# Gathering edge tiles once into a ring that items address by register, in a four-layer graph network

**Trace summary.** How to read it: one execution, slowest core, us unless ns; L and a number is a source line. 1 busy time by engine, 2 the same in 40 slices (tenths; PEclk the granted TensorE clock), 3 DMA queues, 4 the chain that set the end, 5 groups by cost and what they waited for, 6 DMA issues and landing times. The chain is left out here.

```text
span 1890.3 us, 37031 instructions
## 1 busy us (share of the span) xinstructions
PE 1422.7 (75%) x8212; PEld 953.0 (50%) x8212; DVE 1390.9 (74%) x3708; ACT 755.8 (40%) x2366; POOL 1038.6 (55%) x1187
## 2 busy tenths in 40 slices
PE   1755528757777777777772788999999999999887
PEld 1645417533333333333341445667767767777642
DVE  4878877846555555555584765699999999999967
ACT  0422208631111111121161652465655566556555
POOL 3255500047777777777705505677777777777400
PEclk9555555878677777777786898999999999999995
DMA  4667710157777777777724325466667667666522
GB/s 106 188 173 192 191 35 8 54 173 224 224 225 223 224 220 217 216 232 217 213 77 78 98 68 160 123 189 195 192 191 198 192 191 192 195 190 191 152 77 90
DMA packets 329791, 311.61 MB, mean 165 GB/s; under 512 B 173044, under 2 KB 267150, under 8 KB 328741
## 3 DMA queue, kind: packets, MB, share of 16 engines
q1 hardware_dynamic: 268485, 168.81, 31.4%
q0 software_dynamic: 45328, 123.85, 23.9%
q10 hardware_dynamic: 15808, 17.04, 2.7%
HBM read 230.71 MB, written 78.75 MB: 164 GB/s over the span
## 5 line engine op out<-in xcount | busy, mean ns | idle before, releaser
L1929 POOL DMA_INDIRECT arena<-l_table,src_idx x440 | 463.8, 1054 | 245.5 <-issue 99.7
L1200 POOL DMA_INDIRECT arena<-gcn_table,src_idx x440 | 419.5, 953 | 291.9 <-POOLq L1065 154.0
L1305 PE MATMUL banks<-arena,onehot 128*128 128x272 f32 x880 | 366.2, 547 | 157.7 <-DVE onehot L1316 48.9
L1351 DVE TENSOR_TENSOR acc<-acc,banks 128x272 f32 x440 | 192.3, 437 | 225.0 <-PE banks L1305 219.2
L1305 PEld LDWEIGHTS banks<-arena,onehot 128*128 128x128 f32 x880 | 194.4, 251 | 300.5 <-issue 118.4
L2101 ACT ACTIVATE x<-banks 128x512 f32<-128x512 f32 (+1 forms) x233 | 138.1, 593 | 274.2 <-PE banks L2008 133.1
L1259 ACT ACTIVATE place_ring<-banks,ones 128x512 bf16<-128x512 f32 x110 | 75.6, 687 | 427.1 <-PE banks L1291 424.9
L2002 PE MATMUL banks<-xr_parts,place_ring 128*128 x1320 | 219.2, 276 | 15.5 <-DMA place_ring<-places_d 7.8
L2147 ACT ACTIVATE x<-arena,wbuf 128x64 f32<-128x64 f32 x880 | 222.3, 341 | 2.3 <-PE banks L2071 1.5
L2302 DVE TENSOR_TENSOR acc<-acc,banks 128x264 f32 x440 | 184.8, 420 | 24.1 <-DVE acc L2302 14.6
L2008 PE MATMUL banks<-arena,ident 128*128 128x260 f32 x660 | 199.5, 384 | 0.0
(11 more groups left out here) (394 smaller groups left out, 2347.3 us busy)
## 6 DMA issues: line engine op xcount, KB each, us to landing
onehots_d<-onehot SPq DMA_DIRECT2D x110, 256.0 KB, 2.9
onehot<-onehots_d SPq DMA_DIRECT2D x56, 256.0 KB
acc<-src_rows_d SPq DMA_DIRECT2D x110, 128.0 KB, 3.8
acc<-dst_rows_d SPq DMA_DIRECT2D x110, 128.0 KB, 4.2
places_d<-place_ring SPq DMA_DIRECT2D x110, 128.0 KB, 3.3
place_ring<-places_d SPq DMA_DIRECT2D x110, 128.0 KB
place_ring<-attr_parts_d SPq DMA_DIRECT2D x440, 32.0 KB
x<-onehots_d SPq DMA_DIRECT2D x54, 256.0 KB
```

What stands on the lines that cost most here:

```text
L1200: pool.indirect_dma_start(g_ring[:, t % RING, 0:FEAT], None, gcn_table, bass.IndirectOffsetOnAxis(ap=src_idx[:, t:t + 1], axis=0)).then_in ...
L1305: pe.matmul(bank[u % ACC_BANKS][:, 0:GCN_COLS], onehot[:, u, :], g_ring[:, u, :], start=True, stop=True).then_inc(summed1, 1)
L1351: dve.tensor_tensor(into, into, bank[t % ACC_BANKS][:, 0:GCN_COLS], ALU.add).then_inc(added1, 1)
L1929: pool.indirect_dma_start(slots[:, t % SLOTS, :], None, l3_table, bass.IndirectOffsetOnAxis(ap=src_idx[:, t:t + 1], axis=0)).then_inc(rows ...
```

**Starting point.**

| what | value |
|---|---|
| median of three runs | 1891.71 us (1891.17 to 1893.27) |
| the profiled execution | 1892.16 us, its span 1890.3 us |
| TensorE matmul busy | 1422.7 us (75%) |
| VectorE busy | 1390.9 us (74%) |
| GpSimd busy | 1038.6 us (55%) |
| ScalarE busy | 755.8 us (40%) |
| gathers of the second layer, 440 on GpSimd | 419.5 us busy, 953 ns each |
| sums of the second layer, 880 matmuls for 440 items | 366.2 us busy, 547 ns each |
| mean granted clock of TensorE | 0.81 |

**Computes.**

```python
deg = segment_sum(ones, dst, N)                       # the last layer: mean edge attribute of a node
loop_attr = segment_sum(edge_attr, dst, N) / max(deg, 1)

def _L1_gnn_ref(x, edge_index, weight, bias, ...):    # the second layer
    ...
    norm = dinv[src] * dinv[dst]
    h = xb @ weight
    msg = norm[:, None] * h[src]
    out = segment_sum(msg, dst, N) + bias             # self loops included in src, dst
    return relu(out)
...
x = x + _L1_gnn_ref(layernorm_relu(x), ...)
```

**Change tried.** The 416 edge tiles are gathered once each, into a ring of 32 slots. An item's slot is its edge tile's number modulo 32, worked out by VectorE for all items and read by TensorE into registers, 20 items at a time. The source indices by edge tile are made in the first layer's score stage: a load, a cast on VectorE, four transposes on TensorE and a cast back. The attributes are loaded for an edge tile straight from the input, so that the gathers and stores which laid them out by item in the first layer are gone.

```diff
@@ first layer, projection: SyncE and GpSimd @@
-                for b in range(BLOCKS):
-                    sp.wait_ge(attrs_in[b], 16)
-                    sp.dma_start(edge_attr_d[b * IPB * P:(b + 1) * IPB * P, :].rearrange("(p e) f -> p (e f)", e=P),
-                                 attr_stage[b % 2]).then_inc(attrs_out[b], 16)
...
-                for b in range(BLOCKS):
-                    sp.wait_ge(attrs_out[b], 16)
...
-                def attrs(b):
-                    if b >= 2:
-                        pool.wait_ge(attrs_out[b - 2], 16)
-                    pool.indirect_dma_start(attr_stage[b % 2], None, io["edge_attr"],
-                                            bass.IndirectOffsetOnAxis(ap=group_i[:, b:b + 1], axis=0)).then_inc(attrs_in[b], 16)
-                attrs(0)
-                attrs(1)
...
-                attrs(2)
-                attrs(3)
@@ first layer, scores: SyncE, TensorE, VectorE @@
+        EDGE_BLOCK = EDGE_TILES // BLOCKS
+        src_rows_i = arena[0:EDGE_BLOCK, 9216:9216 + BLOCKS * P].bitcast(I32).rearrange("p (b e) -> p b e", b=BLOCKS)
+        src_rows_f = arena[0:EDGE_BLOCK, 9728:9728 + BLOCKS * P].rearrange("p (b e) -> p b e", b=BLOCKS)
+        edge_src = arena[:, 10560:10560 + EDGE_TILES].bitcast(I32)
...
+                sp.dma_start(src_rows_i, io["src_tiles"].rearrange("(b p) e -> p b e", b=BLOCKS)).then_inc(src_rows_in, 16)
...
+                pe.wait_ge(src_rows_made, 1)
+                for b in range(BLOCKS):
+                    ins = pe.transpose(bank[6][:, b * EDGE_BLOCK:(b + 1) * EDGE_BLOCK], src_rows_f[:, b, :], ident[0:EDGE_BLOCK, 0:EDGE_BLOCK])
+                ins.then_inc(src_turned, 1)
                 segment_max_pe(pe, seg0, scores, 1, masked0)
...
+                dve.wait_ge(src_rows_in, 16)
+                dve.tensor_copy(src_rows_f, src_rows_i).then_inc(src_rows_made, 1)
                 c.link(dve.tensor_tensor(er_edges, er_picked[:, :, 0], er_picked[:, :, 1], ALU.add))
...
                 dve.sem_inc(masked0, 1)
+                dve.wait_ge(src_turned, 1)
+                c.link(dve.tensor_copy(edge_src, bank[6][:, 0:EDGE_TILES]))
                 segment_max_dve(dve, c, seg0, top, 1)
@@ second layer @@
+        ROWS_KEPT = 32
+        edge_ring = arena[:, 0:ROWS_KEPT * GCN_COLS].rearrange("p (s f) -> p s f", s=ROWS_KEPT)
+        edge_of = keeps_row[:].bitcast(I32)
+        slot_of = starts_row[:].bitcast(I32)
...
-                for t in range(ITEMS):
-                    if t >= RING:
-                        pool.wait_ge(summed1, t - RING + 1)
-                    pool.indirect_dma_start(g_ring[:, t % RING, 0:FEAT], None, gcn_table,
-                                            bass.IndirectOffsetOnAxis(ap=src_idx[:, t:t + 1], axis=0)).then_inc(rows1_in[t % RING], 16)
+                for e in range(EDGE_TILES):
+
+                    if e >= RING:
+                        pool.wait_ge(summed1, e - RING + 1)
+                    pool.indirect_dma_start(edge_ring[:, e % ROWS_KEPT, 0:FEAT], None, gcn_table,
+                                            bass.IndirectOffsetOnAxis(ap=edge_src[:, e:e + 1], axis=0)).then_inc(rows1_in[e % RING], 16)
...
+                sp.dma_start(edge_of, edge_tile_d.unsqueeze(0)).then_inc(edge_of_in, 16)
...
-                    sp.dma_start(g_ring[:, slot * CHUNK:(slot + 1) * CHUNK, FEAT:GCN_COLS],
-                                 edge_attr_d[c * CHUNK_EDGES:(c + 1) * CHUNK_EDGES, :].rearrange("(u e) f -> e u f", e=P)
-                                 ).then_inc(attrs_landed[slot], 16)
+                    if c < EDGE_TILES // CHUNK:
+                        at = c * CHUNK % ROWS_KEPT
+                        sp.dma_start(edge_ring[:, at:at + CHUNK, FEAT:GCN_COLS],
+                                     io["edge_attr"][c * CHUNK:(c + 1) * CHUNK, :].rearrange("u (e f) -> e u f", e=P)
+                                     ).then_inc(attrs_landed[slot], 16)
...
+                pe.wait_ge(slots_known, 1)
                 for t in range(ITEMS):
                     u = t % RING
+                    if t % G == 0:
+                        slots_at = item_tiles(pe, t, G, slot_of, ROWS_KEPT - 1)
...
-                    if u % CHUNK == 0:
+                    if u % CHUNK == 0 and t < EDGE_TILES:
                         pe.wait_ge(attrs_landed[u // CHUNK], 16 * (t // RING + 1))
                     pe.wait_ge(onehot1, t + 1)
-                    pe.wait_ge(rows1_in[u], 16 * (t // RING + 1))
+                    if t < EDGE_TILES:
+                        pe.wait_ge(rows1_in[u], 16 * (t // RING + 1))
                     if t >= ACC_BANKS:
                         pe.wait_ge(added1, t - ACC_BANKS + 1)
-                    pe.matmul(bank[u % ACC_BANKS][:, 0:GCN_COLS], onehot[:, u, :], g_ring[:, u, :], start=True, stop=True
+                    pe.matmul(bank[u % ACC_BANKS][:, 0:GCN_COLS], onehot[:, u, :],
+                              edge_ring[:, bass.ds(slots_at[t % G], 1), :].rearrange("p a f -> p (a f)"), start=True, stop=True
                               ).then_inc(summed1, 1)
...
+                dve.wait_ge(edge_of_in, 16)
+                c.link(dve.tensor_scalar(slot_of, edge_of, ROWS_KEPT - 1, None, ALU.bitwise_and))
+                dve.sem_inc(slots_known, 1)
                 for t in range(AHEAD):
                     make_onehot(t)
```

More of the change, by code:

```diff
@@ L185, in build @@
         src_rows_d = dram("src_rows_d", [ITEMS * P], BF16)
-        edge_attr_d = dram("edge_attr_d", [ITEMS * P, EDGE_DIM])
         attr_parts_d = dram("attr_parts_d", [PAIRS, P, ATTR_COLS], BF16)
@@ L211, in build @@
         lists_in = [sem(f"lists_in{b}", kept=True) for b in range(BLOCKS)]
-        attrs_in = [sem(f"attrs_in{b}", kept=True) for b in range(BLOCKS)]
-        attrs_out = [sem(f"attrs_out{b}", kept=True) for b in range(BLOCKS)]
         rows_ready = sem("rows_ready")
@@ L249, in build @@
         loc_b = lists[:, 1856:2112].bitcast(BF16).rearrange("p (b e) -> p b e", b=BLOCKS)
-        attr_stage = [work[3][0:IPB, :], flat(acc[:])[0:IPB, 0:2048]]
         item_least = sb("item_least", [IPB, 2, BLOCKS])
@@ L906, in build, with _ @@
         top = logits[:, :, 1:2]
+        EDGE_BLOCK = EDGE_TILES // BLOCKS
+        src_rows_i = arena[0:EDGE_BLOCK, 9216:9216 + BLOCKS * P].bitcast(I32).rearrange("p (b e) -> p b e", b=BLOCKS)
+        src_rows_f = arena[0:EDGE_BLOCK, 9728:9728 + BLOCKS * P].rearrange("p (b e) -> p b e", b=BLOCKS)
+        edge_src = arena[:, 10560:10560 + EDGE_TILES].bitcast(I32)
+        src_rows_in = sem("src_rows_in")
+        src_rows_made = sem("src_rows_made")
+        src_turned = sem("src_turned")
         with nc.Block() as block:
+            @block.sync
+            def _(sp):
+                sp.dma_start(src_rows_i, io["src_tiles"].rearrange("(b p) e -> p b e", b=BLOCKS)).then_inc(src_rows_in, 16)
             @block.tensor
             def _(pe):
+                pe.wait_ge(src_rows_made, 1)
+                for b in range(BLOCKS):
+                    ins = pe.transpose(bank[6][:, b * EDGE_BLOCK:(b + 1) * EDGE_BLOCK], src_rows_f[:, b, :], ident[0:EDGE_BLOCK, 0:EDGE_BLOCK])
+                ins.then_inc(src_turned, 1)
                 segment_max_pe(pe, seg0, scores, 1, masked0)
@@ L1170, in build @@
         SPLIT_STEP = ITEMS // SPLITS
+        ROWS_KEPT = 32
+        edge_ring = arena[:, 0:ROWS_KEPT * GCN_COLS].rearrange("p (s f) -> p s f", s=ROWS_KEPT)
+        edge_of = keeps_row[:].bitcast(I32)
+        slot_of = starts_row[:].bitcast(I32)
+        edge_of_in = sem("edge_of_in")
+        slots_known = sem("slots_known")
         own_rows_in = sem("own_rows_in")
```

**After the run.** New time over old: 0.9961, so close to no change.

The change took 1885.86 us in the median (1881.93 to 1890.12, 14 runs) where the kernel before, beside it, took 1892.74 us (1889.62 to 1897.35, 14 runs): ratio 0.9961, 95% interval 0.9950 to 0.9972, that is 5.3 to 9.5 us less. The profiled execution took 1889.42 us, 3.6 us over the median; its span is 1887.6 us.

A forecast was written before the change was run, and what follows sets the result against it. The prediction took GpSimd to bound the second layer. Its terms, -9.5 (30.0 less 20.5 given back) - 2.3 + 2.5 + 0.8, summed to -8.5 us, giving 1883 us, range 1877 to 1891, faster 0.74.

The forecast's parts named there:

- 24 gathers of 1.25 us, 30.0 us off the bounding engine: Second layer: 416 gathers instead of 440, at 1.25 us an item, take 30.0 us off GpSimd.
- The tail gives back 20.5 us: End of the second layer: 24 spare items at 0.8 us, 19.2 us, plus 1.3 us for a reload of slots.
- The staging ahead of the mask work, -2.3 us: First layer: two attribute gathers no longer stand ahead of the mask work that VectorE waits for, 2.3 us less.
- The load at the start of the score stage, +2.5 us: Score stage: VectorE now waits for a load at its start, 1.6 us, with a copy of 0.6 us; +2.5 us.
- The load ahead of the second layer's own, +0.8 us: Start of the second layer: a load put ahead of its own loads delays its first matmul by some 0.8 us.
- The other side: Second layer: slot loads and register addressing stall TensorE, 1 us at each of 22 loads, giving 1905 us; slower had 0.08.

**Why the prediction was right.**

The kernel became 0.39% faster (0.28 to 0.50%), 1885.86 us for 1892.74; 1883 us was forecast, and faster. The main cause is in the second layer, which GpSimd bounds with one gather per 1.25 us. With 416 gathers instead of 440 its row of gathers got 29.2 us shorter (556.4 to 527.2 us from first start to last start), and 21.0 us of that came back behind the last gather, because an item still waits for the gather of its own number and the 24 items without one are left for the end. Net: -8.2 us in that stage. That the number of gathers does it was shown by the kernel before with its last 24 gathers and the waits for them left out and nothing else changed: its second layer took 551.2 us for 561.6, and the kernel 1883.6 us for 1895.4.

- *24 gathers of 1.25 us, 30.0 us off the bounding engine.* Right: 29.2 us. Of the fixed 2 us of a transfer that GpSimd issues, the Trainium skill, DMA: Bandwidth & Descriptors, section Anatomy of one DMA, counts the generation of descriptors as small. The measurement decides here: it is not the landing (3.4 us in the median) that bounds the row, but the 0.95 us for which each gather keeps GpSimd busy and the 0.30 us between two; how much of the 0.95 us is the generation of descriptors no trace shows.
- *The tail gives back 20.5 us: 24 items at 0.8 us and 1.3 us for slots.* Right in size, 21.0 us, and in the pace, 0.81 us, which makes 19.4 us of it, a pause of 1.55 us for a load of destination terms included. The 1.3 us were booked for the wrong thing, and that the sum fits is luck there: no pause for slots stands out. The other 1.6 us lie ahead of the spare items, since the sum of the last gathered item ended 6.8 us after its gather's start, where it had been 5.3; TensorE's granted clock was 0.60 in that stretch, before 0.95, and whether that is all of it is open. That the tail is a matter of waits and not of work was shown by letting each item wait for its own edge tile: the same gathers and sums then took 534.0 us in place of 553.5, the stretch behind the last gather fell from 26.3 to 5.3 us, and the kernel took 1870.8 us, ratio 0.9875 to the kernel before.
- *The staging ahead of the mask work, -2.3 us.* Right mechanism, too small: counted from the stage's first load, VectorE's first scan came 3.1 us sooner. The two gathers were priced at 2.3 us, but the first of them started only 0.76 us after that load, and the mask work that now stands first starts 0.06 us after it. The pass over the edges behind it ended 4.0 us sooner. In the four traces with the staging that stretch is 3.8 us longer in the mean than in the four without. The times show it less well: 1895.5 us with the staging for 1891.4 without it beside each other, with intervals that overlap, and in an earlier comparison the same ratio to the kernel before with and without it, 0.996.
- *The load at the start of the score stage, +2.5 us.* Right mechanism, too small: +3.5 us. (The two figures that the forecast names, 1.6 us for the load and 0.6 us for a copy, add up to 2.2; where the rest comes from it does not say.) The 1.6 us were read from a load of 10 KB; this one brings 208 KB in rows of 512 bytes, took 2.75 us from its issue to its first use, and kept VectorE idle for 3.04 us. By the formula of the Trainium skill, DMA: Bandwidth & Descriptors, section Anatomy of one DMA, which is for transfers issued by GpSimd, an estimate for 208 KB is 2.5 us; this load is issued by SyncE and took a little longer. With the cast of the loaded indices moved to GpSimd the stage lost 3.2 of the 3.5 us, and the kernel took 1881.4 us, ratio 0.9922 to the kernel before.
- *The load ahead of the second layer's own, +0.8 us.* Did not come: from the first gather to the first matmul it was 12.2 us, before 12.6 us. The first load of edge attributes was in fact issued later, 7.8 us after the first gather for 7.4, but its matmul started 4.4 us after that issue for 5.2 when the attributes came from the copy laid out by item.
- *The other side, that loads of twenty slots stall TensorE beyond what eight gathers ahead cover.* Did not come: from 400 to 900 us GpSimd waited 35.4 us for TensorE where it had waited 40.6. The kernel before with its last 24 gathers left out, without any register, had a second layer of 551.2 us, and the five traces with registers and the same row of waits have 551.2 to 554.8 us, so a cost of about 2 us is not excluded.

By stage the forecast was -8.7 us in the second layer, -2.3 for the staging and +2.5 for the load; the stretches in the traces are -8.2, -4.0 and +3.5. That their sum, -8.6 us, comes so near to the forecast of -8.5 is luck, since the misses of 0.5, 1.7 and 1.0 us cancel. The mechanism and the main term are not luck. The times give 5.3 to 9.5 us less, 7.4 by the ratio. One thing that the forecast did not have may lie between the two: a row of 32 small matmuls just ahead of the second layer took 6.9 us in four of the six traces with the ring, both of the unaltered change among them, and 4.0 us in both traces without it. Whether the change makes the longer row more frequent is open.

**What to carry to other kernels.**

Work that is taken off the bounding engine is worth its time only where the rest of the pipeline may move up: if consumers keep waiting by their own number instead of for what they read, the items without a producer bunch behind the last one, and here 21 of 29 us came back. Before counting such a gain, follow one consumer's wait to its producer, and price the part that is left over at the consumers' pace. A load that a barrier has put at the head of an engine's work costs its whole latency, here 3.0 us; giving its first use to an idle engine brought back 3.2 us of the stage. Issuing it a stage earlier might do the same, but was not run.

**What the runs showed of the hardware.**

TensorE's addressing of an operand by register shows in the change's trace as one 46 ns instruction per item on its queue. The stage shows no cost that could be told from none; about 2 us in 440 items are not excluded.

The 32 small matmuls that sum by node, just ahead of the second layer, took about 4 us in some executions and 6.9 us in others, of the same kernel too. With the staging put back, the first trace and the second (us, busy of the engines, granted clock):

```profile
337.40:341.20 3.80, 3.80 (x34) 3.73 (x32) 0.95 (x3) 0.00 (x0) 0.00 (x0) 0.93 0.00 1
```

```profile
340.70:347.30 6.60, 6.60 (x33) 6.60 (x32) 0.81 (x3) 0.00 (x0) 0.00 (x0) 0.50 0.00 0
```

The clock granted was 0.93 in one and 0.50, the lower of the two levels (1.2 GHz), in the other; TensorE had stood idle ahead of the stage in both. The row in the kernel before, and in the change's first trace:

```profile
334.22 3.98 PE L1088 MATMUL banks<-tile_onehot,xr_parts 110*128 110x25 f32 x32
```

```profile
334.02 6.86 PE L1087 MATMUL banks<-tile_onehot,xr_parts 110*128 110x25 f32 x32
```

In the change's trace a weight load of the row takes 333 ns in the median, in the kernel before 192, and yet the granted clock reads 1.00 there. It reads 1.00 through all of the first 390 us of that trace, where the kernel before reads 0.61 and is no slower: in that stretch the record does not follow the pace. The change's second trace and the one with the cast on GpSimd are alike, 6.9 us at a recorded 1.00. So the longer row stands in four of the six traces with the ring, and in neither of the two without (4.0 us each). It is not fixed by the kernel, as the pair above shows, but eight traces do not tell whether the change makes it more frequent. It is 2.9 us, as large as two terms of the sum, and the reason why the stretches were compared and not the spans.
